# Spread classes loaded behind the mask tiles, and the test, weight and slot stages one row tile later

## The edit

SyncE issues the remaining mask loads ahead of the class read-back instead of behind it. VectorE does the masks with the folds four tiles behind them, and the class comparisons, codes, constants and the first group of weights after all of them; `weights(1)` comes before `plain_rows(2)`, and `plain_rows(6)` ahead of the hits. The test moves from tile 4 to 5, the weights' turning from 5 and 6 to 6 and 7, the slot stage from 7 to 8; the squares are taken two by two, and one tile fewer is left for the last stage.

```diff
--- before.py
+++ after.py
@@ -59,13 +59,13 @@
     CAP = 14
     BATCH = 4
     BATCHES = TESTED // BATCH
-    TEST_TILE = 4
-    TURN_W = {5: (0, 4), 6: (4, 8)}
-    COUNTS = {1: (1, 2), 2: (2, 3), 3: (3, 4), 4: (4, 7), 5: (7, 9), 6: (9, T)}
-    SLOT_TILE = 7
+    TEST_TILE = 5
+    TURN_W = {6: (0, 4), 7: (4, 8)}
+    COUNTS = {1: (1, 2), 2: (2, 4), 3: (4, 6), 4: (6, 8), 5: (8, T)}
+    SLOT_TILE = 8
     LATE = 9
     AHBUF = 4
-    assert SLOT_TILE + 4 == T and LATE + 2 == T
+    assert SLOT_TILE + 3 == T and LATE + 2 == T
     WHOLE = 12582912.0
 
     def rows(t):
@@ -710,12 +710,12 @@
             sp.wait_ge(class_kept, 1)
             sp.dma_start(pair_dram[0:2 * TESTED * P, :].rearrange("(e i) o -> e (i o)", i=P),
                          class_rows[:]).then_inc(class_stored, 16)
+            for t in range(ABUF, T):
+                load_a(t)
             sp.wait_ge(class_stored, 16)
             sp.dma_start(onehot.rearrange("p e i -> p (e i)"),
                          pair_dram[0:2 * TESTED * P, :].rearrange("(o n) i -> o (n i)", o=1).broadcast_to(
                              [P, 2 * TESTED * P])).then_inc(class_spread, 16)
-            for t in range(ABUF, T):
-                load_a(t)
             for n, b in enumerate((bq, bk)):
                 sp.dma_start(bias_row[:, n, :], b.rearrange("(o p) -> o p", p=P)).then_inc(bias_in, 16)
 
@@ -901,22 +901,24 @@
             count_a(0)
             for t in range(1, SLOT_TILE):
                 keep_a(t)
-                if t == TEST_TILE + 1:
+                if t == TEST_TILE:
                     act.wait_ge(a_masked, T)
                     for n, w in enumerate((Wq, Wk)):
                         act.dma_start(w_raw[:, n, :, :], w.rearrange("(o p) c -> p o c", p=P)).then_inc(w_in, 16)
+                if t == TEST_TILE + 1:
                     for b in range(BATCHES):
                         keep_test(b)
+                    keep_ah(t - 2)
                 for u in range(*COUNTS.get(t, (0, 0))):
                     count_a(u)
-                keep_ah(t - 1)
-                for k in range(*TURN_W.get(t, (0, 0))):
-                    keep_w(k)
-                if t == SLOT_TILE - 1:
+                if t != TEST_TILE:
+                    keep_ah(t - 1)
+                if t in TURN_W:
+                    for k in range(*TURN_W[t]):
+                        keep_w(k)
                     act.wait_ge(a_counted, T)
-                    for m in range(CC):
+                    for m in range(CC // 2 * (t - TEST_TILE - 1), CC // 2 * (t - TEST_TILE)):
                         square_w(m)
-
             keep_a(SLOT_TILE)
             keep_ah(SLOT_TILE - 1)
             keep_a(SLOT_TILE + 1)
@@ -925,10 +927,8 @@
             keep_a(SLOT_TILE + 2)
             keep_hs(0)
             keep_hs(1)
-            keep_ah(SLOT_TILE + 1)
             act.wait_ge(q_done, 1)
             nc.scalar.activation(q_s, p_q, ACT.Copy, scale=1.0 / (SPLIT * W_SPLIT)).then_inc(q_kept, 1)
-            keep_a(SLOT_TILE + 3)
             act.wait_ge(expo_ready, 1)
             nc.scalar.activation(ex[:], expo[:], ACT.Exp, scale=-1.0).then_inc(ex_ready, 1)
 
@@ -1139,7 +1139,6 @@
 
             t = SLOT_TILE + 2
             pe.wait_ge(a_t_kept, t + 1)
-            turn_a(t + 1)
             start_with_others()
             for n in range(2):
                 if n:
@@ -1161,17 +1160,12 @@
                 last = nc.tensor.matmul(p_score[:, 2 * o:2 * o + 2], prod[:, o, :], head_mask[:, :, 0],
                                         start=True, stop=True)
             last.then_inc(score_done, 1)
-            sum_neighbours(t, 6, 2 * T)
-
-            t = SLOT_TILE + 3
-            pe.wait_ge(a_t_kept, t + 1)
-            pe.wait_ge(ah_kept, t - 1)
-            sum_neighbours(t, 0, 6)
+            sum_neighbours(t, 6, 14)
             pe.wait_ge(got_x, 16)
             nc.tensor.matmul(p_y, ident[:], x_sub[:], start=True, stop=False)
             pe.wait_ge(ew_ready, 1)
             nc.tensor.matmul(p_sum, same_row_once[:], ew[:], start=True, stop=True).then_inc(sum_done, 1)
-            sum_neighbours(t, 6, 14)
+            sum_neighbours(t, 14, 2 * T)
             flag = over_flag(pe)
             pe.wait_ge(v_ready, 1)
             nc.tensor.matmul(p_y, same_row_w[:], h_obj, start=False, stop=True).then_inc(y_done, 1)
@@ -1182,7 +1176,6 @@
             for k in range(T - LATE):
                 nc.tensor.matmul(p_late_over[k][:], over_late[:, k, :], h_obj, start=True,
                                  stop=True).then_inc(late_over_done, 1)
-            sum_neighbours(t, 14, 2 * T)
             dense_tensor(pe, flag)
 
         @block.vector
@@ -1404,42 +1397,41 @@
             measure(2)
             mask(1)
             scales(2)
+            mask(2)
             split(4, 8)
-            mask(2)
+            mask(3)
+            mask(4)
             split(8, T)
-            dve.wait_ge(a_masked, 3)
-            any_neighbour(1)
-            any_neighbour(2)
-            for t in range(3, T):
+            dve.wait_ge(a_masked, 5)
+            for t in range(5, T):
                 mask(t)
-                if t == 4:
-                    codes()
-                if t == 5:
-                    one_hots(0)
-                if t == 6:
-                    constants()
-                if t == 7:
-                    one_hots(1)
-                dve.wait_ge(a_masked, t + 1)
+                any_neighbour(t - 4)
+            dve.wait_ge(a_masked, T)
+            for t in range(T - 4, T):
                 any_neighbour(t)
+            one_hots(0)
+            codes()
+            one_hots(1)
+            constants()
+            weights(0)
             dve.wait_ge(packed_done, 1)
             V.tensor_copy(packed, p_packed).then_inc(packed_ready, 1)
             for b in range(BATCHES):
                 pick(b)
             candidates()
-            weights(0)
             plain_rows(0)
             plain_rows(1)
             for k in range(0, 4):
                 low_w(k)
+            weights(1)
             plain_rows(2)
             plain_rows(3)
             for k in range(4, 8):
                 low_w(k)
-            weights(1)
             plain_rows(4)
             plain_rows(5)
             weights(2)
+            plain_rows(6)
 
             dve.wait_ge(w_squared, CC)
             then_wait(V.reduce_sum(w_total[:], w_square[:], AX.X))
@@ -1527,7 +1519,6 @@
 
             dve.wait_ge(got_obj, 16)
             V.tensor_tensor(h_obj[:], parts_obj[:, 0, :], parts_obj[:, 1, :], ALU.add)
-            plain_rows(SLOT_TILE + 1)
             dve.wait_ge(got_mark, 16)
             then_wait(V.tensor_scalar(own_sub[:], mark_sub[:], 0.0, None, ALU.is_lt))
             V.scalar_tensor_tensor(out=count_sub[:], in0=own_sub[:], scalar=float(RADIX), in1=mark_sub[:],
```

## The computation

```python
h = jnp.maximum(_layernorm(x, axis=-1), 0.0)
q = (h[sub] @ Wq.T + bq).reshape(-1, HEADS, DK)      # 10000 pairs (sub, obj), HEADS = 8, DK = 64
k = (h[obj] @ Wk.T + bk).reshape(-1, HEADS, DK)
att = ((q * k).sum(-1) / np.sqrt(DK)).T
scores = zeros(HEADS, n, n).at[:, sub, obj].set(att)
scores = jnp.where(adj == 0, -jnp.inf, scores)
scores = scores.at[:, di, di].set(1e-07)
out = x + (softmax(scores, axis=2).sum(axis=0) / HEADS) @ h
```

## Baseline

| | |
|---|---|
| times | 154.61, 158.47, 158.92 us; median 158.47 us |
| the profiled execution | 154.77 us, span 152.9 us, mean granted clock 0.904 |
| TensorE matmul busy | 97.7 us (64%), 638 instructions |
| VectorE / ScalarE / GpSimd busy | 92.7 / 71.6 / 62.2 us |
| DMA | 24.50 MB, mean 160 GB/s |
| chain of waits, by engine | TensorE 31%, DMA 25%, VectorE 18%, SyncE's queue 8%, ScalarE 6% |

### Its profile

One profiled execution on the slowest core, in us unless ns is written; L12 is line 12 of the kernel. 1 busy time (PEld: TensorE's weight loads), 2 busy tenths in 40 slices (PEclk: granted clock), 3 DMA queues, 4 the chain that ended last, 5 costly groups with the idle time before them and its releaser, 6 DMA issues.

```text
span 152.9 us, 1944 instructions
## 1 busy us (share of the span) xinstructions
PE 97.7 (64%) x638; PEld 55.0 (36%) x638; DVE 92.7 (61%) x274; ACT 71.6 (47%) x128; POOL 62.2 (41%) x62
## 2 busy tenths in 40 slices
PE   0000269279899607993968790899509999999500
PEld 0000223025445304453535440446207787554200
DVE  3697499799999522457976549705964122419730
ACT  3349289950978920778148759732203430002000
POOL 4777878788788710000777770002314020000200
PEclk9999999959999975899699999599985899999975
DMA  2999729999864947931060601696695032000120
GB/s 63 371 376 276 194 58 342 385 392 358 284 228 166 391 177 176 388 125 40 0 250 26 245 30 48 165 38 17 47 183 198 4 137 73 0 0 6 42 87 25
DMA packets 13385, 24.50 MB, mean 160 GB/s; under 512 B 5218, under 2 KB 5354, under 8 KB 13243
## 3 DMA queue, kind: packets, MB, share of 16 engines
q1 hardware_dynamic: 10315, 21.01, 43.8%
q0 software_dynamic: 2000, 1.22, 4.9%
q10 hardware_dynamic: 1056, 2.10, 4.3%
HBM read 16.25 MB, written 8.19 MB: 160 GB/s over the span
## 4 chain that ended last, share of the span: by engine, by line
PE 31%; DMA 25%; DVE 18%; SPq 8%; ACT 6%; issue 6%; DVEq 1%; ACTq 0%; POOLq 0%
PE p_ah L976 16%; DMA a_space<-in_adj_dram 14%; DMA pair_dram<-class_rows 6%; DMA parts_sub<-h_dram,slot_i 5%; PE p_s L1043 4%; SPq L709 4%; DVE a L1341 3%; DVE w_space L1252 3%; ACT hs_t L814 2%; PE p_w L998 2%; SPq L702 2%; ACT a_t L847 2%; PE p_w L953 1%; PE p_s L1012 1%; PE p_w L1031 1%
## 5 line engine op out<-in xcount | busy, mean ns | idle before, releaser
L976 PE MATMUL p_ah<-h_parts,a_t 128*128 128x512 f16 (+3 forms) x242 | 65.2, 414 | 5.3 <-ACT a_t L849 5.1
L764 POOL DMA_INDIRECT adj_at<-in_adj_dram,pair_at_i x35 | 40.2, 1148 | 11.9 <-issue 10.4
L976 PEld LDWEIGHTS p_ah<-h_parts,a_t 128*128 128x128 f16 (+3 forms) x242 | 24.9, 107 | 34.5 <-issue 8.6
L764 POOL DMA_INDIRECT adj_cand<-in_adj_dram,cand_at_i x14 | 14.4, 1029 | 22.7 <-DVE cand_at_i L1279 18.7
L963 PE MATMUL p_tr<-ident,a 128*128 128x128 f16 (+3 forms) x121 | 9.4, 233 | 18.3 <-DVE a L1341 11.8
L963 PEld LDWEIGHTS p_tr<-ident,a 128*128 128x128 f16 (+3 forms) x121 | 8.2, 108 | 21.1 <-DVE a L1341 12.3
L847 ACT ACTIVATE a_t<-p_tr 128x1280 f16<-128x1280 f16 (+1 forms) x11 | 13.1, 1191 | 5.4 <-PE p_tr L963 5.4
L858 ACT ACTIVATE hs_t<-a 128x1354 f16<-128x1354 f16 (+1 forms) x11 | 14.7, 1332 | 0.4
L1341 DVE TENSOR_SCALAR a<-a_space 128x1354 f16<-128x1354 f32 (+1 forms) x11 | 9.6, 872 | 7.2 <-DMA a_space<-in_adj_dram 7.1
L867 ACT ACTIVATE ah<-p_ah 128x512 f32<-128x512 f32 x9 | 5.3, 590 | 16.4 <-PE p_ah L976 12.7
L886 ACT ACTIVATE w_space<-p_w 128x512 f16<-128x512 f32 x11 | 6.6, 597 | 8.5 <-PE p_w L998 8.2
(11 more groups left out here) (202 smaller groups left out, 137.5 us busy)
## 6 DMA issues: line engine op xcount, KB each, us to landing
a_space<-in_adj_dram SPq DMA_DIRECT2D x10, 677.0 KB, 8.8
w_space<-pair_dram SPq DMA_DIRECT2D x1, 2816.0 KB, 9.7
out_dram<-o_t SPq DMA_DIRECT2D x10, 256.0 KB, 2.7
ah_dram<-ah SPq DMA_DIRECT2D x9, 256.0 KB, 3.7
xt<-in_x_dram SPq DMA_DIRECT2D x2, 1024.0 KB, 6.7
h_dram<-h_parts SPq DMA_DIRECT2D x2, 1024.0 KB
a_space<-in_L_gnn_Wq_dram ACTq DMA_DIRECT2D x1, 1024.0 KB, 8.8
a_space<-in_L_gnn_Wk_dram ACTq DMA_DIRECT2D x1, 1024.0 KB, 14.4
```

The costliest lines, as they stand in the source:

```text
L764: return pool.indirect_dma_start(dst, None, flat(adj), bass.IndirectOffsetOnAxis(ap=at, axis=0))
L976: last = nc.tensor.matmul(p_ah[t % 2][0:r, :], a_t[0:rows(j), t % TBUF, j, 0:r], half[0:rows(j), j, :], start=(n == 0), stop=(n == 2 * T - 1))
```

## Expected

It took TensorE's waits for other engines as the limit (97.7 us of work in 152.9 us): 0 in the middle and minus 3.4 us in the tail, about minus 3 us from the median, gave 154.5 us, range 150.8 to 158.

## Measured

The edit cost 7.4% of the run time.

| | before | after |
|---|---|---|
| median | 156.8 us (154.61 to 158.92, 4 runs) | 166.15 us (165.97 to 166.94, 4 runs) |
| ratio, after over before | | 1.0738, interval 1.0671 to 1.0805 |
| span of the profiled execution | 152.9 us | 164.3 us |
| TensorE busy | 97.7 us | 98.0 us |
| VectorE busy | 92.7 us | 93.0 us |

Work and bytes are the same; the 11.4 us of span are waits. Runs that lay apart from the others at a lower granted clock are left out of the ratios, not of the medians.

What follows compares the result with a forecast made beforehand.

Steps and rivals of the forecast that it cites:

- The test itself starts about when it did: Test moved from tile 4 to tile 5: claimed to start near 58 us as before, with one tile more done.
- the base product of the slot stage: Product opening the slot stage: claimed to stay at 102 to 103 us, as before.
- the hole of 6.17 us: TensorE's wait at tile 4 for VectorE's last mask and fold; tile 4's sum, about 4.9 us, was to fit in.
- New waits of 4 us for the first finished row tile and of 2 to 3 us for the squares of the weights: TensorE after the tests: about 4 us for a copy behind the first row tile, then 2 to 3 us for squares.
- one of 4.91 us: TensorE's wait for all four squares of the weights before the change; claimed to shrink in exchange for the new stalls.
- The tail gives 3.4 us: Ahead of the sum over the pairs: eight products left of 22, 3.0 us off, and 0.4 us for the last turn.
- a sum of nothing in the middle: Filled wait, new stalls and shorter squares wait before the tail: claimed to net 0, minus 1.5 to plus 2 us.
- The risk that it named: First-row-tile stall and late copies of tiles 6 and 7 add over 4 us, lower clock after: 159.5 us; slower, chance 0.12.

## Review

### Why the prediction was wrong

It forecast 154.5 us, 2 to 3% faster; the change took 166.15 us.

**The main cause.** The change put 8.5 us of VectorE's work, the class comparisons, codes, constants and first weights, between the test and two transfers that land late: the last mask load (74 rows) and, issued right behind it, the 2816 KB read-back of the classes. The load was issued 9.7 us earlier than before the change, but took about 16.7 us instead of 10.1, so the last mask came only 3.2 us earlier; the read-back took 23.4 us instead of 9.7. Behind the mask VectorE had five folds instead of one, then 1.5 us of waiting for the read-back, then the 8.5 us. The first test product started 8.9 us later (69.1 instead of 60.2 us), the larger of two losses. The account of the span: 9.85 us more up to the pairs' slots, 6.2 us more in the gather of their rows, 4.7 us less in the tail, which makes 11.4 us.

Runs show both halves. VectorE's half: with 5.3 us of that work moved ahead of the last mask the first test started 5.8 us earlier (time 163.1 us), and with the loads and VectorE's work both in their old order it started at 60.2 us (158.4 us). The transfers' half: with everything as changed but the one load issued as 64 and 10 rows, the last mask was made at 43.3 instead of 53.2 us, the first test started at 60.9 us, and the time fell from 166.15 to 157.7 us. That it is not bandwidth shared with the feature stores was shown by holding those back: 167.7 us, and the mean busy share of the 16 DMA engines was 0.14 in the last 2.5 us around the load's landing, about two engines.

By the Trainium skill, "DMA: Bandwidth & Descriptors", section "Why a DMA increments its semaphore by 16 and not by 1", a copy issued from SyncE uses the largest number of engines, up to 16, that divides the size of the slowest dimension on both sides; worked out from that, 16 engines for 128 or 64 rows, 10 for 10, and 2 for 74. The traces agree as far as they go: a share of 0.13 at 29 GB/s just behind the load's issue before the change (two of 16 are 0.125), 0.14 with the feature stores held back, and 8.5 us gained by the split. Which engines the 74 rows took no view here lists.

**Step by step.**

- *"The test itself starts about when it did, near 58 us, with one tile more done."* This step failed; the first test product started at 69.1 us, and the base product of the slot stage, put at 102 to 103 us, at 112.6 us. The prediction gave no time to the moved read-back, nor to the work of VectorE that now stands behind it, and no reason why they should cost nothing. The read-back was issued at 36.8 us and landed at 60.25 us, and the 8.5 us of comparisons, codes, constants and weights behind it were all on the path. With 5.3 us of that list moved ahead of the last mask, the first test stood at 63.4 us and the time was 163.1 us. A row in hand that warned of it was the last load itself: before the change too, 391 KB took 10.1 us where the median load of 677 KB took 8.8 us.
- *Tile 4's sum fits into the hole of 6.17 us.* Right: TensorE ran it and packed the fold at 59.1 us, without a wait. It then stood 8.85 us until VectorE had done the work behind the read-back, so the hole came back larger, one instruction later.
- *New waits of 4 us for the first finished row tile and of 2 to 3 us for the squares of the weights, in exchange for a shorter wait where there had been one of 4.91 us.* Right in kind and near in size: 4.17 us ahead of the first weight turn, then 2.83 and 2.84 us. From the first test to the pairs' slots both kernels need about the same, 45.0 us before and 45.9 us after.
- *The gather of the pairs' rows.* It was not in the sum at all, and it is the second cause, 6.2 us: 8.1 to 14.3 us. The gather lands at about the time, at most 3.1 us later, when the store of 1354 two-byte marks ends, which is 17 to 18 us after that store's issue. The change has the marks issued 4.6 us ahead of the gather, behind the seventh row tile's store, where they had been 8.9 us ahead. With the marks as 128 packets of 20 bytes the gather took 8.1 us; on top of the split load this took the time from 157.7 to 152.5 us. Moving the marks three tiles forward alone gave a gather of 11.6 us and no measurable time, so the delay is not simply the time since their issue. By the Trainium skill, "DMA: Bandwidth & Descriptors", section "Specifications", a transfer needs 512 bytes or more for full rate and a smaller one is read, modified and written; here the DMA engines' mean busy share was 0.96 at 27 GB/s between 97.4 and 106.2 us before the change, just behind the marks' issue. The slowness agrees with the page; that it comes from reading and modifying no run shows.
- *The tail gives 3.4 us: 3.0 from 14 products fewer ahead of the sum over the pairs, 0.4 from a turning that is gone.* Right: these products took 1.76 instead of 4.77 us, and the turning, 0.38 us, was gone. From the gather's landing to the sum it took 17.9 instead of 22.6 us, 4.7 us less; the other 1.3 us are a higher granted clock of TensorE behind the landing, which nothing in the prediction stands for.
- *The whole.* With the load split and the marks in longer runs the changed kernel took 152.5 us, 2.2% under the kernel before. That fits a sum of nothing in the middle and 3.4 us in the tail, but it doesn't prove the change worth so much: the kernel before was not run with the same two edits. The stages shifted alone, with the loads and VectorE's work in their old order, took 158.4 us, 1.6% over: the tail gave less than the longer gather and a new wait of ScalarE for the last mask cost.

The risk that it named, waits behind the first row tile and late copies, up to 159.5 us, is not what happened: those waits came as reckoned. It had no entry for either of the two causes that the runs showed.

### What to carry to other kernels

When work is moved behind a transfer, give a time both to the landing and to all the work that then stands between the landing and the next need; here it was 8.5 us of VectorE's work, most of which had lain between earlier masks. Before a large transfer is moved behind another, look at how the one ahead goes through the queue, not only at its bytes: a load whose landing takes longer than that of a larger one, with most DMA engines idle beside it, may be on few engines, and what was issued behind it here was held up with it. A ragged last tile can be cut in two; here 64 and 10 rows in place of 74 did it, and no other cut was run. And the store of single two-byte values delayed the gather issued behind it: lay such a store out in runs, or put it where nothing is waited for in the next 18 us.

### What the runs showed of the hardware that was not expected

- A load of 74 rows of 5.4 KB (391 KB) held up the read-back behind it: with 64 plus 10 rows in its place the 2816 KB landed 13.9 us after their issue instead of 23.4 us.
- Two DMA transfers can be under way with the engines idle on average: share 0.14 at 49 GB/s over 2.5 us, with the feature stores held back.
- 1354 packets of two bytes took 17 to 18 us from issue to completion, for 2.7 KB; with 1280 of them joined into 128 it was 11.4 us.
